# A decoder layer on eight cores: another order of all steps on every engine, the filler matmuls among them

## The chip, the cores and the metric

The kernel runs on all eight cores of one Trainium2 chip. Each core does an eighth of the batches and exchanges nothing with the others. The metric is the device time of one execution in microseconds (us), taken from the slowest core. Less is better.

## What is computed

One pre-norm decoder layer on `x`, 64 batches of 64 positions by 256 features, in float32: gated self-attention with 16 heads of 16 features, cross-attention to `ctx_2048` (same shape) with 8 heads, and a mixture of 8 experts of which each token uses 2. Cut to what matters:

```python
def attn(h):                       # 16 heads of 16; S = 64
    q, k, v = (heads(h @ W.T + b) for W, b in ((Wq, bq), (Wk, bk), (Wv, bv)))
    scores = einsum('bhqd,bhkd->bhqk', q, k) / 4
    truth   = sigmoid(truth_gate) * 0.01 * norm(k, axis=-1)
    logp    = log_softmax(scores)
    entropy = -sum(exp(logp) * logp, axis=-1)
    balance = sigmoid(balance_gate) * entropy / log(S) * 0.1
    order   = sigmoid(order_gate) * arange(S) / S * 0.05
    justice = sigmoid(justice_gate) * (mean(scores, -1) - scores) * 0.1
    harmony = -sigmoid(harmony_gate) * 0.1 * mean(abs(scores[..., 1:] - scores[..., :-1]), -1)
    p = softmax(scores - truth + balance + order + justice + harmony)
    return concat(einsum('bhqk,bhkd->bhqd', p, v)) @ Wo.T + bo

def xattn(q, kv, gamma):           # 64 positions are split in 8 heads of 8; attends over the 256 features
    qh, kh = q.reshape(B, 8, 8, 256), kv.reshape(B, 8, 8, 256)
    sm = softmax(einsum('bhdq,bhdl->bhql', qh, kh) / sqrt(8))
    return gamma * einsum('bhql,bhdl->bhdq', sm, kh).reshape(B, 64, 256)

def ffn(x):                        # top 2 of 8 experts, 256 -> 128 -> 256
    logits = x @ router_w.T
    w, idx = softmax of top_k(logits, 2)
    expert_out = einsum('enf,efd->end', silu(x @ w1) * (x @ w2), w3)
    return sum over the two chosen experts of w * expert_out

x = x + attn(layernorm(x))
x = x + xattn(layernorm(x), ctx_2048, gamma)
x = x + ffn(layernorm(x))
```

## The kernel before

**Tiles and steps.** A core has 8 batches. Two batches make a tile of 128 rows, so there are four tiles, numbered 0 to 3 (`u` or `k`). The self-attention and the experts go by tile; the cross-attention goes by batch `b` (0 to 7) and head `h` (0 to 7). "`row_max0(1)`" below means the step `row_max0` for tile 1.

**Self-attention of a tile.** VectorE (DVE) takes the statistics of x and normalises it (`normalise_x`, L1290, out `xhat`); TensorE (PE) transposes it (`transpose_x`, L503) and ScalarE (ACT) copies the result to `hT` (L813). PE projects (`project_qk` L514, `project_v` L526; `project_bv` L492 for the bias, which waits for the weights `wvo`), ACT copies to `qT`, `kT`, `ksq` (L826 to L830) and `vblk` (L845, the step `values`). PE forms the scores (L540) and the norms of the keys (`norms`, L553). ACT copies the scores to `s_sb`, half by half (`evacuate_scores0` and `1`, L854). DVE takes row maxima per half (`row_max0`, `row_max1`, L1333), subtracts them (L1341, out `dd`), takes differences of neighbours (L1348); ACT takes exponentials of them (`exp_plain` L870, `exp_scaled0` and `1` L861); PE transposes the exponentials (L560) and multiplies by the values (`times_v`, L568, L576), DVE divides (`attended`, L1394), PE projects out (`project_out`, L582) and DVE adds x (`residual1`, L1400). The result is x1. GpSimd (POOL) does several of the elementwise steps of tiles 1 to 3. The buffers `s_sb`, `e` and the PSUM banks are shared by the tiles, so a step of tile 1 also waits until tile 0 has left them.

**Self to cross.** DVE normalises x1 (the square root comes from ACT, `rsqrt_x1`, L784) to `q_tile` (L1412) and splits it in three bfloat16 parts whose sum is the float32 value (`q_part`, L1416 to L1421). They go through DRAM to get another layout: `store_q(u)` (L419, three transfers) and `load_q(b)` (L431, 288 KB, into `qs`). The context is split in the same way: `context_hi` (ACT L905), `context_rest` (POOL), `context_mid` (ACT L909), `context_lo`; then `store_k(u)` (L400) and `load_k(u)` (L413, three transfers of 192 KB into `ks`).

**Cross-attention of a batch.** PE forms the scores of a head once only to find their maxima (`cross_scores`, L594), DVE reduces them (`cross_max`, L1425, 64 of them). The maxima of a batch are split (`split_max`), transposed by PE (`transpose_max`, L607), copied by ACT (`evacuate_max`, L923, out `mT`), and written as extra rows under `qs` by `load_m(b)` (L436), a DMA. Then PE forms the scores again, now less their maxima (`cross_probs`, L621), ACT exponentiates (`cross_exp`, L916), PE sums with the values (`cross_sums`, L635), and the result goes through DRAM (`store_o` L441, `load_nd` L451) to `residual2` on POOL or DVE. Then the tile is normalised again and goes through the router and the experts (PE L681, L691, L701, L711; ACT L960, L976; DVE L1497, L1506) to `store_out`.

**Fillers.** `keep_clock` (L486) is a matmul of zeros, 128 by 512 in bfloat16, that nobody reads. There are 32 of them among the steps of PE, all in the first part of the program; they are printed as `S<-y_out`, since the zeros lie in the buffer of the output.

**What sets the order.** Each engine, and the queue of transfers that SyncE (SP) issues, has one list of instructions that it goes through in order. The list comes from the table `START`: for each step it holds a slot number per tile, batch or head. Each engine's block runs over the slots and emits what is due in each; within one slot the order of the lines in the block decides. The numbers are positions in a queue, not times. What makes an instruction wait is its semaphores, and these waits are in the steps themselves:

```python
def due(slot, step):
    return [i for i, start in enumerate(START[step]) if start == slot]
...
            for slot in range(SLOTS):
                for u in due(slot, "store_q"):
                    store_q(u)
                for b in due(slot, "load_q"):
                    load_q(b)
...
```

Of the kernel before, what the change touches and what calls it, by code (L numbers as in the profile page):

```python
# [23 lines left out]
class Link:  # L24
# [44 lines left out]
    "subtract_max0": [13, 18, 27, 46],
    "row_max1": [12, 23, 37, 64],  # L70
    "differences": [14, 24, 31, 47],
    "subtract_max1": [15, 20, 30, 50],
    "row_abs": [16, 25, 49, 70],
    "row_sum": [17, 21, 34, 77],
    "row_z": [18, 27, 50, 79],
    "row_sed": [22, 31, 56, 85],
    "attended": [26, 35, 61, 91],
    "stats_x1": [30, 41, 67, 98],
    "queries": [32, 34, 51, 100],
    "identity16": [38],  # L80
# [18 lines left out]
    "evacuate_qk0": [2, 14, 34, 57],
    "evacuate_qk1": [4, 16, 35, 59],  # L100
    "context_hi": [5, 15, 26, 43],
    "values": [12, 28, 38, 79],
    "context_mid": [11, 25, 50, 88],
    "order_weights": [8],
    "evacuate_scores0": [9, 19, 40, 62],
    "evacuate_scores1": [10, 20, 42, 67],
    "exp_plain": [17, 32, 49, 77],
    "exp_scaled0": [18, 27, 45, 68],
    "exp_scaled1": [22, 39, 48, 78],
    "evacuate_probs0": [23, 31, 47, 73],  # L110
    "logs": [21, 37, 58, 94],
    "evacuate_probs1": [24, 41, 51, 84],
    "row_weight": [30, 44, 65, 103],
    "evacuate_aT": [33, 46, 70, 109],
    "residual1": [29, 39, 66, 96],
    "rsqrt_x1": [36, 52, 75, 118],
    "query_hi": [None, 54, 80, 121],
    "query_mid": [None, 55, 82, 122],
    "evacuate_max": [56, 76, 86, 99, 120, 132, 145, 156],
# [6 lines left out]
    "evacuate_sums": [74, 96, 112, 119, 142, 149, 169, 174],
    "inverse_den": [107, 130, 157, 176],
    "rsqrt_x2": [115, 140, 165, 178],
    "evacuate_xnT": [117, 148, 175, 180],
    "second_weight": [123, 154, 179, 181],  # L130
# [1517 lines left out]
```

How the kernel before makes its waits and increments, by code:

```python
    def __call__(self, ins):  # L30
        ins.then_inc(self.sem, 1)
        self.n += 1
        self.eng.wait_ge(self.sem, self.n)
# [1 line left out]
    def mark(self, ins):  # L35
        ins.then_inc(self.sem, 1)
        self.n += 1
# [2 lines left out]
    def until(self, k):  # L40
        self.eng.wait_ge(self.sem, k)
# [348 lines left out]
            def load_ones(u):  # L390
                sp.wait_ge(ones_done, 1)
                sp.wait_ge(ks_cleared, 2 * u + 2)
                sp.dma_start(ks[MAX_ROW:P, 2 * u:2 * u + 2, :, :].rearrange("p b h c -> p (b h) c"),
                             minus_ones[:].unsqueeze(1).to_broadcast([PARTS, 2 * HX, D])).then_inc(ones_in[u], 16)
# [1 line left out]
            def store_k(u):  # L397
                sp.wait_ge(cp_ready, u + 1)
                for i in range(PARTS):
                    sp.dma_start(kp_dram[u, :, i].rearrange("d h c -> h d c"), cp[:, u % 2, i, :]).then_inc(kp_stored[u], 16)
# [1 line left out]
            def load_k(u):  # L402
                sp.wait_ge(kp_stored[u], 16 * PARTS)
                b0 = 2 * u % RING
                if u >= RING // 2:
                    sp.wait_ge(st_ready, 2 * HX * (u - RING // 2 + 1))
                else:
                    sp.wait_ge(ks_cleared, 2 * u + 2)
                a = kp_dram[u]
                row = 2 * HX * D
                for i in range(PARTS):
                    sp.dma_start(ks[i * PARTS * DX:(i + 1) * PARTS * DX, b0:b0 + 2, :, :].rearrange("p b h c -> p (b h c)"),
                                 bass.AP(a.tensor, a.offset, [[row, PARTS * DX], [1, row]])).then_inc(k_loaded[u], 16)
```

## Time and profile before

| | |
|---|---|
| time, median of three runs | 173.13 us (171.64, 173.13, 174.61) |
| the profiled execution | 174.2 us, its slowest core's span 172.4 us |
| spans of cores 0 to 7 | 166.4, 172.4, 165.7, 171.2, 167.2, 170.5, 166.5, 169.6 us |
| mean granted clock of cores 0 to 7 | 0.979, 0.950, 0.989, 0.950, 0.980, 0.970, 0.979, 0.980 |
| busy on the slowest core | TensorE 155.2, VectorE 125.6, ScalarE 110.9, GpSimd 75.0 us |

All rows below are of one profiled execution. Its time was 174.2 us; 1.8 us of that lie outside the slowest core's span. The clock is TensorE's as a share of full speed (2.4 GHz), so 0.50 in a row is its lower level, 1.2 GHz. The cores run the same program on data of the same size, and still differ by 6.7 us: the even ones end at 165.7 to 167.2 us, the odd ones at 169.6 to 172.4 us.

### The profile page before, as it was taken

The numbers are of one execution on the slowest core, as the hardware profiler recorded it, in microseconds if no ns is written. First come the engines' busy times: TensorE is split into PE (matmuls) and PEld (weight loads), VectorE is DVE, ScalarE is ACT, GpSimd is POOL, SyncE is SP. The second block draws the span as 40 slices with busy tenths as digits, with TensorE's granted clock in tenths as the row PEclk, the third lists the DMA queues.
The fourth block names the chain that finished last, engine by engine and source line by source line (L and its number), as shares of the span: only waits on it lengthen the run. The fifth ranks groups of instructions, "written<-read, shape, count | busy, mean of one in ns | idle before, by whom it ended". The sixth has DMA issues, their size and how long they took to land.

```text
span 172.4 us, 3478 instructions; the slowest of 8 cores (165.7 to 172.4 us)
## 1 busy us (share of the span) xinstructions
PE 155.2 (90%) x1180; PEld 99.0 (57%) x1180; DVE 125.6 (73%) x327; ACT 110.9 (64%) x264; POOL 75.0 (44%) x138
## 2 busy tenths in 40 slices
PE   6988769977669968999999999999999999999993
PEld 2565547955625844676455544767654665355772
DVE  5947999648959878999998999689576501667230
ACT  4166999388373278798879577757687863834420
POOL 8965498947657958789821310440001000000000
PEclk9999997599785699999999999999999999999999
DMA  3899950251272025602424625001200000000000
GB/s 52 289 298 293 344 179 0 49 139 36 60 165 62 0 49 166 156 24 68 131 50 124 178 73 167 11 4 58 71 30 3 0 10 28 0 0 0 0 30 30
DMA packets 9987, 14.77 MB, mean 86 GB/s; under 512 B 1793, under 2 KB 8337, under 8 KB 9297
## 3 DMA queue, kind: packets, MB, share of 16 engines
q1 hardware_dynamic: 9969, 14.55, 29.8%
q8 instruction: 9, 0.15, 0.4%
q14 instruction: 9, 0.07, 0.1%
HBM read 11.49 MB, written 2.88 MB: 83 GB/s over the span
## 4 chain that ended last, share of the span: by engine, by line
PE 61%; DMA 13%; ACT 9%; DVE 8%; issue 4%; SPq 3%; POOL 0%; POOLq 0%; ACTq 0%; DVEq 0%
PE L L711 8%; PE T L621 8%; PE S L594 7%; PE O L635 7%; DMA qs<-q_parts 6%; PE L L691 5%; PE L L514 4%; DMA wvo<-in_wvo 4%; PE L L681 3%; DMA q_parts<-q_part 2%; DVE mx L1425 2%; PE T L691 2%; PE S L681 2%; PE L L701 2%; PE L L582 2%
## 5 line engine op out<-in xcount | busy, mean ns | idle before, releaser
L1425 DVE TENSOR_REDUCE mx<-S 128x2 f32<-128x512 f32 x64 | 41.7, 685 | 7.8 <-PE S L594 7.4
L916 ACT ACTIVATE pr<-T 128x512 f32<-128x512 f32 x64 | 36.0, 594 | 7.2 <-PE T L621 6.4
L594 PE MATMUL S<-ks,qs 125*128 125x256 bf16 x128 | 23.9, 284 | 2.8 <-DVE mx L1425 1.2
L621 PE MATMUL T<-qs,ks 128*128 128x256 bf16 x128 | 22.3, 274 | 1.7 <-DMA qs<-mT 1.2
L594 PEld LDWEIGHTS S<-ks,qs 125*128 125x128 bf16 x128 | 11.0, 102 | 12.1 <-DVE mx L1425 5.6
L635 PE MATMUL O<-pr,vaug 128*32 128x256 f32 x256 | 16.9, 385 | 0.1
L621 PEld LDWEIGHTS T<-qs,ks 128*128 128x128 bf16 x128 | 10.7, 97 | 9.9 <-DMA qs<-mT 3.3
L711 PE MATMUL L<-w,e 128*128 128x256 f32 x64 | 15.1, 381 | 0.2 <-ACT e L976 0.2
L711 PEld LDWEIGHTS L<-w,e 128*128 128x128 f32 x64 | 11.8, 190 | 2.8 <-issue 1.0
L691 PE MATMUL L<-w,xnT 128*128 128x512 f32 x24 | 11.6, 606 | 0.7 <-ACT s_sb L960 0.7
L486 PE MATMUL S<-y_out 128*128 128x512 bf16 x32 | 10.0, 437 | 1.3 <-POOL y_out L1053 1.3
L681 PE MATMUL L<-w,xnT 128*128 128x512 f32 x24 | 11.1, 600 | 0.0
L635 PEld LDWEIGHTS O<-pr,vaug 128*32 128x32 f32 x256 | 6.8, 109 | 6.6 <-ACT pr L916 2.2
L976 ACT ACTIVATE e<-L 128x512 f32<-128x512 f32 x8 | 4.7, 596 | 7.6 <-PE L L701 7.6
L1098 POOL TENSOR_TENSOR dif_ed<-e,dd 128x1024 f32<-128x1024 f32 x4 | 9.4, 2361 | 0.2 <-ACT e L870 0.2
L514 PE MATMUL L<-hT,wqk 128*128 128x128 f32 x48 | 9.4, 377 | 0.1
L514 PEld LDWEIGHTS L<-hT,wqk 128*128 128x128 f32 x48 | 8.9, 286 | 0.7 <-ACT hT L813 0.6
L1155 POOL CAST mp<-mx 128x16 bf16<-128x16 f32 x6 | 1.2, 197 | 16.2 <-DVE mx L1425 16.1
L1497 DVE SCALAR_TENSOR_TENSOR e<-s_sb,wt,L 128x128 f32<-128x128 f32 x24 | 6.7, 343 | 1.2 <-issue 1.2
L1506 DVE TENSOR_TENSOR y_out<-L,x_tiles 128x256 f32<-128x256 f32 x4 | 1.7, 423 | 7.7 <-PE L L711 7.6
L1085 POOL TENSOR_TENSOR dd<-s_sb,rows 128x512 f32<-128x512 f32 x6 | 6.3, 1042 | 1.8 <-DVE rows L1333 1.8
L691 PEld LDWEIGHTS L<-w,xnT 128*128 128x128 f32 x24 | 4.1, 190 | 4.8 <-issue 2.9
(214 smaller groups left out, 329.6 us busy)
## 6 DMA issues: line engine op xcount, KB each, us to landing
w<-in_w SPq DMA_DIRECT2D x3, 1024.0 KB, 14.0
ks<-k_parts SPq DMA_DIRECT2D x12, 192.0 KB
qs<-q_parts SPq DMA_DIRECT2D x8, 288.0 KB
k_parts<-c_part SPq DMA_DIRECT2D x12, 64.0 KB, 2.9
q_parts<-q_part SPq DMA_DIRECT2D x12, 64.0 KB, 2.0
o_scratch<-o_sb SPq DMA_DIRECT2D x6, 128.0 KB, 2.1
num_den<-o_scratch SPq DMA_DIRECT2D x12, 64.0 KB
x_tiles<-in_x SPq DMA_DIRECT2D x4, 128.0 KB, 7.8
```

What stands on the lines that cost most here:

```text
L486: nc.tensor.matmul(S0[:, 0:columns], zeros[:, 0:P], zeros[:, P:P + columns], start=True, stop=True)
L514: last = nc.tensor.matmul(b1[:, (2 * n + m) * P:(2 * n + m + 1) * P], wqk[:, n, kc, m * P:(m + 1) * P], hT[:, kc, :, 0, :], start=kc == 0, ...
L594: last = nc.tensor.matmul(s_bank[h % 2][:, qc * D:(qc + 1) * D], qs[0:MAX_ROW, b % RING, HEADS[h], qc * P:(qc + 1) * P], ks[0:MAX_ROW, b % ...
L621: last = nc.tensor.matmul(t_bank[h % 2][:, lc * D:(lc + 1) * D], ks[:, b % RING, HEADS[h], lc * P:(lc + 1) * P], qs[:, b % RING, HEADS[h], ...
L635: last = nc.tensor.matmul(O[32 * j:32 * j + 4 * DX, 0:D], vaug[:, b, lc, j, 2 * DX * hf:2 * DX * hf + 4 * DX], pr[:, hf, j, lc, :], start= ...
L681: last = nc.tensor.matmul(g_bank(k, i)[:], xnT[:, k % 2, kc, :], w1[:, kc, i * HALF:(i + 1) * HALF], start=kc == 0, stop=kc == KC - 1)
L691: last = nc.tensor.matmul(v_bank(k, i)[:], xnT[:, k % 2, kc, :], w2[:, kc, i * HALF:(i + 1) * HALF], start=kc == 0, stop=kc == KC - 1)
L711: last = nc.tensor.matmul(L2[:, 0:D], hhT[:, e, :], w3[:, e, :], start=e == 0, stop=e == E - 1)
L916: nc.scalar.activation(pr[:, h // 4, h % 4, :, :].rearrange("p l q -> p (l q)"), t_bank[h % 2][:], ACT.Exp, scale=SCALE_X).then_inc(exp_do ...
L1098: tt(ed[:], e1[:], dd[:, u % 2], ALU.mult).then_inc(ed_ready, 1)
L1425: nc.vector.tensor_reduce(mx[:, b, 2 * HEADS[h]:2 * HEADS[h] + 2], s_bank[h % 2][:].rearrange("p (c l) -> p c l", c=2), AX_X, ALU.max).the ...
L1497: ins = nc.vector.scalar_tensor_tensor(out=hh[:, n * P:(n + 1) * P], in0=sg[:, n * P:(n + 1) * P], scalar=wt[:, k % 2, n:n + 1], in1=vb[:, ...
```

## The change

Only the numbers in `START` change. Every engine gets its steps in another order, and the 32 fillers get other places. No instruction, buffer, wait or table of engines changes. A few lines of the diff, of which a reader can see no more than that positions move:

```diff
-    "normalise_x": [2, 7, 10, 24],
+    "normalise_x": [2, 7, 12, 24],
-    "row_max0": [11, 20, 33, 58],
+    "row_max0": [10, 20, 33, 58],
...
-        16, 18, 19, 20, 22, 23, 27, 28, 32, 35, 36, 37, 40, 41, 44, 53,
+        16, 17, 18, 20, 21, 22, 24, 25, 26, 27, 28, 37, 38, 40, 45, 47,
```

What stands on the engines in a row shows more. In these lists a row is a line of the kernel, its operation, output and inputs with shapes, and how often it stands there in a row.

ScalarE, where the scores of tile 1 are copied and the exponentials of tile 0 taken. Before:

```order
L905 ACTIVATE c_part<-c_tiles 128x256
L826 ACTIVATE qT<-T,smalls 128x128
L828 ACTIVATE kT<-T,bkm,smalls 128x2x64 x2
L830 ACTIVATE ksq<-T,smalls 128x128
L870 ACTIVATE e<-dd 128x1024
L861 ACTIVATE e<-dd,coef 128x512
L854 ACTIVATE s_sb<-T 128x512 x2
L885 ACTIVATE rows<-rows 128x16
```

And after:

```order
L826 ACTIVATE qT<-T,smalls 128x128
L828 ACTIVATE kT<-T,bkm,smalls 128x2x64 x2
L830 ACTIVATE ksq<-T,smalls 128x128
L905 ACTIVATE c_part<-c_tiles 128x256
L861 ACTIVATE e<-dd,coef 128x512
L870 ACTIVATE e<-dd 128x1024
L909 ACTIVATE c_part<-c_rest 128x256
L861 ACTIVATE e<-dd,coef 128x512
L845 ACTIVATE vblk<-O 64x2x4x16 x4
L854 ACTIVATE s_sb<-T 128x512
L876 ACTIVATE pT<-L,coef 128x512 x2
```

The copy `s_sb<-T` of tile 1's scores stood behind two exponentials of tile 0; it now also stands behind `context_hi(1)` (L905), `context_mid(1)` (L909), `exp_scaled1(0)` (the second L861) and `values(1)` (L845), and its second half behind `pT`, the copy of tile 0's transposed exponentials.

The queue of transfers (SP), from the first load of keys and queries to the first `load_m`. Before:

```order
L413 DMA ks<-k_parts 24x4096 x3
L419 DMA q_parts<-q_part 16x8x256 x3
L431 DMA qs<-q_parts 72x1x2048
L413 DMA ks<-k_parts 24x4096 x3
L431 DMA qs<-q_parts 72x1x2048
L436 DMA qs<-mT 3x16x128
L419 DMA q_parts<-q_part 16x8x256 x3
```

And after:

```order
L400 DMA k_parts<-c_part 16x8x256 x3
L419 DMA q_parts<-q_part 16x8x256 x3
L431 DMA qs<-q_parts 72x1x2048 x2
L413 DMA ks<-k_parts 24x4096 x3
L400 DMA k_parts<-c_part 16x8x256 x3
L436 DMA qs<-mT 3x16x128
L419 DMA q_parts<-q_part 16x8x256 x3
```

`load_q(1)` now stands ahead of `load_k(1)` instead of behind it, and `store_k(2)` has come ahead of `load_m(0)`.

The same queue later, where the last queries are loaded. Before:

```order
L431 DMA qs<-q_parts 72x1x2048
L451 DMA num_den<-o_scratch 64x1x256 x2
L431 DMA qs<-q_parts 72x1x2048
L436 DMA qs<-mT 3x16x128
L455 DMA out_x<-y_out 128x256
```

And after:

```order
L431 DMA qs<-q_parts 72x1x2048
L451 DMA num_den<-o_scratch 64x1x256 x4
L436 DMA qs<-mT 3x16x128
L431 DMA qs<-q_parts 72x1x2048
L441 DMA o_scratch<-o_sb 128x256
```

The last L431, `load_q(7)`, stood ahead of `load_m(5)` (L436) and now stands behind it.

The fillers (L486 on TensorE): before, 17 stand ahead of `transpose_x(0)`, 3 behind it, 2 behind `project_qk(0)`, 2 behind `transpose_x(1)`, and the other eight behind the scores of tile 0. After, 19 stand ahead of `transpose_x(0)`, 3 behind it, 5 behind `project_qk(0)`, and the other five behind the scores of tile 0.

Beside these: on ScalarE `values(0)` moves ahead of `evacuate_hT(1)` (L813), and on VectorE the row maxima of tile 0 (L1333) move into the middle of `normalise_x(2)` instead of behind it. In the second half of the program most steps change places with a neighbour or two.

## Rows read from the trace of the kernel before

**Rows 1.** The page: span, busy time, granted clock in 40 slices, the group of L486.
```profile
span 172.4 us, 3478 instructions; the slowest of 8 cores (165.7 to 172.4 us)
...
PE 155.2 (90%) x1180; PEld 99.0 (57%) x1180; DVE 125.6 (73%) x327; ACT 110.9 (64%) x264; POOL 75.0 (44%) x138
...
PEclk9999997599785699999999999999999999999999
...
L486 PE MATMUL S<-y_out 128*128 128x512 bf16 x32 | 10.0, 437 | 1.3 <-POOL y_out L1053 1.3
```

**Rows 2.** All cores: span and mean granted clock.
```profile
core 0: 166.4 us, clock 0.979
core 1: 172.4 us, clock 0.950
...
core 3: 171.2 us, clock 0.950
core 4: 167.2 us, clock 0.980
```

**Rows 3.** Stretches of core 0: us, PE, PEld, DVE, ACT, POOL busy, PEclk, DMA, GB/s.
```profile
20.00:30.00 10.00, 7.30 (x93) 4.96 (x91) 9.93 (x12) 9.62 (x27) 8.86 (x15) 1.00 0.42 145
...
60.00:70.00 10.00, 9.77 (x81) 6.21 (x81) 9.59 (x22) 8.54 (x21) 8.48 (x16) 1.00 0.53 136
```

**Rows 4.** The chain that ended last, core 3: start us, us, what.
```profile
41.35 7.13 DMA qs<-q_parts
...
58.76 0.79 SPq L436
```

**Rows 5.** The same chain, core 0.
```profile
45.90 0.42 DVE x_tiles L1400
...
53.92 2.29 DMA qs<-mT
```

**Rows 6.** Instructions in time, core 0, TensorE: start us, us, what.
```profile
18.29 0.58 PE L553 MATMUL L<-smalls,ksq 128*128 128x8 f32 x4 [0.39 <-ACT vblk L845]
...
45.65 0.64 PE L594 MATMUL S<-ks,qs 125*128 125x256 bf16 x2
```

**Rows 7.** Instructions in time, core 0, ScalarE.
```profile
20.17 0.43 ACT L905 ACTIVATE c_part<-c_tiles 128x256 bf16<-128x256 f32 x1
...
22.60 0.76 ACT L861 ACTIVATE e<-dd,coef 128x512 f32<-128x512 f32 x1
23.43 1.09 ACT L854 ACTIVATE s_sb<-T 128x512 f32<-128x512 f32 x2
...
28.29 0.87 ACT L845 ACTIVATE vblk<-O 64x128 f32<-64x128 f32 x4
...
35.14 0.20 ACT L784 ACTIVATE ln<-ln 128x1 f32<-128x1 f32 x1
```

**Rows 8.** Instructions in time, core 0, VectorE.
```profile
24.24 0.67 DVE L1333 TENSOR_REDUCE rows<-s_sb 128x8 f32<-128x512 f32 x1
...
33.81 0.42 DVE L1400 TENSOR_TENSOR x_tiles<-L,x_tiles 128x256 f32<-128x256 f32 x1 [0.22 <-PE L L582]
...
36.77 0.53 DVE L1412 TENSOR_SCALAR q_tile<-x_tiles,stats,ln 128x256 f32<-128x256 f32 x1
```

**Rows 9.** Instructions in time, core 0, issues of the DMA queue.
```profile
41.38 0.84 SPq L431 DMA_DIRECT2D qs<-q_parts  x1
...
98.48 0.77 SPq L431 DMA_DIRECT2D qs<-q_parts  x1
104.52 0.80 SPq L436 DMA_DIRECT2D qs<-mT  x1
```

**Rows 10.** Core 0, TensorE, later in the program.
```profile
109.82 0.61 PE L594 MATMUL S<-ks,qs 125*128 125x256 bf16 x4
```

**Rows 11.** Stretches of core 1, columns as in Rows 3.
```profile
28.50:30.00 1.50, 1.50 (x7) 1.24 (x8) 1.47 (x2) 1.42 (x7) 1.26 (x5) 0.50 0.00 0
```

**Rows 12.** The chain, core 1, where the first group of the attention ends.
```profile
36.59 0.44 DVE x_tiles L1400
```

More of the change, by code:

```diff
@@ L66 @@
     "add_value_bias": [6],
-    "read_norms": [19, 28, 36, 76],
-    "row_max0": [11, 20, 33, 58],
[L69 to L80, printed above, removed]
+    "read_norms": [19, 23, 49, 74],
@@ L81 @@
+    "row_max0": [10, 20, 33, 58],
+    "subtract_max0": [13, 17, 27, 47],
+    "row_max1": [11, 25, 36, 64],
+    "differences": [14, 24, 33, 48],
+    "subtract_max1": [15, 20, 32, 50],
+    "row_abs": [16, 26, 48, 70],
+    "row_sum": [17, 22, 34, 77],
+    "row_z": [18, 28, 53, 81],
+    "row_sed": [21, 31, 56, 85],
+    "attended": [27, 35, 61, 91],
+    "stats_x1": [30, 40, 67, 99],
+    "queries": [32, 35, 52, 101],
+    "identity16": [37],
     "cross_max": [
[4 rows of a table removed]
-    ],
-    "residual2": [94, 68, 138, 144],
@@ L96 @@
+    "hidden1": [113, 139, 153, 155],
+    "centre_x2": [64, 123, 142, 147],
     "residual3": [126, 143, 156, 157],
-    "rsqrt_x": [0, 3, 6, 13],
+    "rsqrt_x": [0, 3, 8, 13],
     "evacuate_hT": [1, 7, 29, 53],
[L99 to L119, printed above, removed]
+    "evacuate_qk0": [2, 14, 35, 57],
@@ new lines @@
+    "evacuate_qk1": [4, 15, 36, 58],
+    "context_hi": [5, 16, 28, 44],
+    "values": [6, 21, 41, 79],
+    "context_mid": [11, 19, 47, 86],
+    "order_weights": [9],
+    "evacuate_scores0": [10, 22, 40, 62],
+    "evacuate_scores1": [12, 25, 42, 68],
+    "exp_plain": [18, 32, 50, 78],
+    "exp_scaled0": [17, 27, 45, 69],
+    "exp_scaled1": [20, 34, 49, 77],
+    "evacuate_probs0": [23, 30, 48, 73],
+    "logs": [26, 39, 60, 96],
+    "evacuate_probs1": [24, 38, 52, 82],
+    "row_weight": [31, 43, 66, 103],
@@ L120 @@
+    "evacuate_aT": [33, 46, 70, 107],
+    "residual1": [29, 38, 66, 98],
+    "rsqrt_x1": [37, 51, 76, 118],
+    "query_hi": [None, 54, 80, 120],
+    "query_mid": [None, 55, 83, 122],
+    "evacuate_max": [56, 75, 88, 99, 121, 131, 145, 157],
     "cross_exp": [
[4 rows of a table removed]
-    ],
[L126 to L130, printed above, removed]
[4 rows of a table added]
+    ],
@@ L138 @@
         0, 1, 2, 3, 4, 5, 6, 7, 8, 9, 10, 11, 12, 13, 14, 15,
-        16, 18, 19, 20, 22, 23, 27, 28, 32, 35, 36, 37, 40, 41, 44, 53,
+        16, 17, 18, 20, 21, 22, 24, 25, 26, 27, 28, 37, 38, 40, 45, 47,
     ],
-    "transpose_x": [17, 26, 43, 65],
-    "project_qk": [21, 30, 47, 69],
-    "project_bv": [24],
-    "project_v": [25, 33, 50, 100],
-    "scores": [29, 34, 51, 80],
-    "norms": [31, 46, 55, 110],
-    "transpose_probs0": [38, 45, 57, 92],
-    "transpose_probs1": [39, 52, 60, 103],
@@ L149 @@
-    "times_v": [42, 54, 73, 114],
-    "transpose_att": [48, 56, 91, 145],
-    "project_out": [49, 58, 95, 151],
+    "transpose_x": [19, 31, 43, 66],
+    "project_qk": [23, 33, 48, 69],
+    "project_bv": [29],
+    "project_v": [30, 35, 52, 100],
+    "scores": [32, 36, 53, 79],
+    "norms": [34, 42, 55, 106],
+    "transpose_probs0": [39, 46, 57, 93],
+    "transpose_probs1": [41, 51, 62, 103],
+    "times_v": [44, 54, 74, 111],
+    "transpose_att": [49, 56, 92, 145],
+    "project_out": [50, 58, 95, 154],
@@ L199 @@
+    "query_rest": [None, 37, 53, 66],
+    "query_lo": [None, 41, 55, 67],
+    "load_ones": [0, 2, 3],
+    "store_k": [1, 5, 10, 26],
+    "load_k": [4, 9, 15, 28],
+    "store_q": [6, 12, 19, 31],
+    "load_q": [7, 8, 13, 14, 21, 22, 32, 36],
+    "load_m": [11, 16, 20, 24, 30, 35, 38, 43],
+    "store_o": [17, 23, 27, 29, 37, 39],
+    "load_nd": [18, 25, 33, 34, 41, 42],
+    "store_out": [40, 44, 45, 46],
 }
```

79 lines of the change are left out of this document (36 added, 43 removed), and 32 rows, old and new, of the table START.

## The prediction, made before the changed kernel was run

> **What bounds the kernel now.** I read the page first: TensorE is busy 155.2 of 172.4 us, and its clock falls in two places, at the very start and in the slices from about 39 to 60 us [rows 1]. Then the cores: the even ones end five us before the odd ones, at a mean clock of 0.98 against 0.95 [rows 2]. Since all run the same program, what sets the time is something that goes well on cores 0 and 4 and badly on 1 and 3.
>
> The stretches split the program in two. From 20 to 30 us VectorE and ScalarE are full (9.93 and 9.62 of 10) while TensorE is not (7.30); from 60 us on TensorE is (9.77 of 10) [rows 3]. The first half is a chain over many engines, the second is TensorE's. The seam is `load_m(0)`, the first transfer of maxima. On core 0 it is issued at 53.92 and the core ends at 166.4, which is 112.5 later; on core 3 it is issued at 58.76 and the end is 171.2, 112.4 later [rows 2, 4, 5]. So the second half is the same length on a quick and on a slow core, and the span is the time of `load_m(0)` plus 112.5. For the slowest core, 172.4, this puts `load_m(0)` near 59.9.
>
> What makes core 3 late: it issues `load_q(0)` at 41.35, core 0 at 41.38, but there the transfer takes 7.13 and lands at 48.48 [rows 4], while on core 0 the first matmul that reads it runs at 45.65 [rows 6], so there it took at most 4.27. Core 0's first group of attention ends its chain at 45.90 with tile 1's `residual1` [rows 5]. Core 1 is late for another reason: its `residual1(0)` runs at 36.59 [rows 12] where core 0's runs at 33.81 [rows 8], 2.78 later, and the clock of core 1 was at its lower level, 0.50, at 28.5 to 30 us [rows 11].
>
> **The change part by part.** First what moves ahead of the critical steps of tile 0.
>
> ScalarE, ahead of `s_sb` of tile 1. That copy starts at 23.43 on core 0 [rows 7]. In front of it come `context_hi(1)`, which stood earlier (no cost here), and newly `context_mid(1)`, `exp_scaled1(0)` and `values(1)`. The first is of the size of the `c_part` row, 0.43, the second of that of `exp_scaled0`, 0.76, the third is 0.87 [rows 7]: together 2.1. Against that ScalarE gains 0.39 earlier, the wait of `norms(0)` for `vblk`, since `values(0)` now stands ahead of `hT(1)` [rows 6]. The rest, 1.7, is an upper bound, since durations of neighbours on ScalarE overlap by a tenth or so each; I take 1.4, so the copy starts at 24.8. Both halves take 1.09 [rows 7], one 0.55, so the first half lands at 24.0 before and at 25.4 now. Its reader began at 24.24, so 0.2 of the slip is slack. `row_max0(1)` on VectorE moves from 24.24 to about 25.4 [rows 8].
>
> VectorE is full in that stretch [rows 3], so this would be no loss if other work filled it. It does in part: `normalise_x(2)` gives its place to the row maxima of tile 0, and `row_sed(0)` to `row_sum(1)`. But the row maxima stand first now and wait for `s_sb` of tile 0, and nothing behind them can pass. That costs 0.5 to 0.9 of backlog, part of the same 1.2. I take 1.0 for what reaches `residual1(0)`: 33.81 becomes 34.8 [rows 8].
>
> From there to `load_q(0)` lies the chain `rsqrt_x1(0)` at 35.14 [rows 7], `q_tile` at 36.77 [rows 8], the three stores, and the load at 41.38 [rows 9]. In the new order `rsqrt_x1(0)` stands behind one more exponential, which I put at 0.1 (34.8 is 1.0 late, ScalarE would reach it 1.1 to 1.5 late). So `load_q(0)` is issued at about 42.5, 1.1 later.
>
> On core 0 this does not yet set the first cross scores, since tile 1 does (45.90 [rows 5]). Tile 1 slips by less, about 0.55 as I estimate it, half of tile 0's: its `values(1)` and one exponential of tile 0 come earlier now, so less stands ahead of its own exponentials. `load_q(0)` lands at 42.5 + 4.27 = 46.8 at the latest, tile 1 ends at 46.45; the first `cross_scores` go from 45.65 [rows 6] to about 46.5, 0.8 late. Of this `transpose_max(0)` gives back 0.2 to 0.3, since it now stands ahead of `cross_scores(1, 1)`. On core 3, where the load decides, the whole 1.1 goes through, less the same 0.2. The sum for `load_m(0)`: between 0.5 and 1.1, and I take **+0.9**, nearer to the cores where the load decides, since these are the slowest.
>
> Fillers. The 32 take 0.437 on average [rows 1], most of them at the lower clock; at the higher one the same columns take about half, 0.22. Two more stand ahead of `transpose_x(0)` and cost up to 0.9 if TensorE and not x is what is late there. Three more stand behind `project_qk(0)`, in a place where TensorE waits for the weights `wvo` for a time that has no row here: nothing if the wait covers them, 0.7 if it doesn't. Two that stood behind `transpose_x(1)` and three later ones are gone and give 0.4 to 1.1 back. I take 0 to 0.1 as the net, inside the sum above, since ScalarE and not TensorE is full from 20 us on [rows 3]. The fillers after 13 us are fewer, five for eight; what that does to the clock is a rival below, as no row shows it.
>
> The queue of transfers. `load_q(1)` ahead of `load_k(1)`: nothing waits for either before `load_q(0)`'s scores are through, and both are issued long before the seam. `store_k(2)` ahead of `load_m(0)`: its parts, which ScalarE and GpSimd have made while it was idle, are ready before `load_m(0)`, so it costs nothing; if the context of tile 2 were later than 53.9, `load_m(0)` would wait behind it. `load_q(7)` behind `load_m(5)`: its issue goes from 98.48 to 105.4 at the earliest, behind the 0.80 of `load_m(5)` at 104.52 [rows 9]. It is first read by `cross_scores(7, 0)` near 109.8 [rows 10], now 110.7. With loads of 4.3 to 7.1 and the 0.9 of slip, it lands between 110.6 and 113.4: a stall from nothing to 2.7. As the queue is quiet there, I take nothing.
>
> The rest of the second half stays TensorE's: same matmuls, neighbours changed, and the last experts wait in the same manner; ±0.3.
>
> The sum: 172.4 + 0.9 = 173.3 of span, and with the 1.8 outside it 175.1 in such an execution. The profiled one (174.2) lay 1.1 above the median of 173.13. On the median's scale it is 173.13 + 0.9 = **174.0**.
>
> One rule is weighed here. The first `load_q` took 7.13 on core 3 and at most 4.27 on core 0 [rows 4, 6], with `load_k(1)` issued right behind it on both. The Trainium skill, DMA: Bandwidth & Descriptors, section Queues, rings and completion order, says that on each DMA engine descriptors are consumed in the order of the ring, though a later one may finish its write first. By it, what is issued behind `load_q(0)` can't hold it up much, and the swap gives nothing; the sum stays. Core 0's row agrees with that, core 3's neither way.
>
> **The rivals.**
>
> A, the odd cores get quick loads. If what made `load_q(0)` slow on core 3 is `load_k(1)`, three transfers of 192 KB right behind, then with `load_q(1)` (288 KB) there the load lands as on core 0, TensorE doesn't idle and its clock stays up. The slowest core would then be like core 4: 167.2 + 0.9 = 168.1, 4.3 under 172.4, so 173.13 − 4.3 = 168.8. For it: that is the one difference of the two kinds of core [rows 2, 4]. Against: core 0 has the same `load_k(1)` behind its load and is quick.
>
> B, slower: the clock. With fewer fillers in the middle and ScalarE and VectorE a microsecond later, TensorE idles more between 20 and 35 us, and the slowest core gets one more stretch at 0.50, as core 1 had at 28.5 [rows 11]. Its price there was 36.59 − 33.81 = 2.8 [rows 8, 12], on top of 0.9: 173.13 + 3.7 = 176.8. It decides if a core that is slow for its load also falls in that stretch. Against: the fillers that went stood where TensorE also had real work within a microsecond.
>
> C, slower: `load_q(7)` lands late, as worked out above, 1.5 in the middle and 2.7 at most: 175.5, up to 176.7. Against: 4.3 was enough on core 0 at a busier time.
>
> D, no difference: VectorE's and ScalarE's slips are absorbed where the chain waits for something else, as tile 1 absorbs a part on core 0. Then 173.1.
>
> **How the numbers follow.** The forecast has 0.47, D 0.20, A 0.14, B 0.14, C 0.05. About 2% is what a measurement of this kernel can tell from no change: under 169.7 or over 176.6. The likeliest is 174.0. The range: A lies at 168.8 and B at 176.8; to leave out no more than 2 in 10 it goes from 170.5, past the middle of the way to A (whose 0.14 stay outside with a little of D), to 177.2, just over B. Faster by over 2% is A, 0.14. Slower is most of B with the far end of C, 0.13. The rest, 0.73, is within 2%.
>
> **What would show it.** In the profile after: `s_sb` of tile 1 on core 0 near 24.8 instead of 23.43; `row_max0(1)` near 25.4; `residual1(0)` near 34.8; `load_q(0)` near 42.5; `load_m(0)` near 54.8 on core 0 and near 60.8 on the slowest core; the end 112.5 after it on all. TensorE full at 60 to 70 as before. The wait of `norms(0)` for `vblk` gone. No wait for `qs` at `cross_scores(7, 0)`. Right for A: the odd cores with `load_q(0)` under 5 us and a clock of 0.98. Right for B: 0.50 between 20 and 35 us on the core that ends last. The prediction is wrong if the 112.5 changes by more than half a microsecond, or if the slips of ScalarE don't reach `residual1(0)`.

## The result: 1.8% slower, where 0.5% was forecast

| | before | changed |
|---|---|---|
| median of four runs | 173.87 us | 176.22 us |
| lowest and highest | 171.64, 174.61 | 174.97, 177.71 |
| ratio | | 1.018, 95% interval 1.010 to 1.026 |

The changed kernel is slower by 1.0 to 2.6%. The forecast was 174.0 us, 0.9 above before; the measured rise is 2.35 by the medians and about 3.1 by the ratio. The direction was right and the time lies in the range, but the rise is about three times as large as the sum of the prediction. Executions in which the cores of one die ran slower, or which came out over 1.5% above the fastest of their kernel, are left out of the ratios here and below, and the profiled one of the changed kernel (177.71 us) is among them, so I read from it what all its cores show, and check sizes on the kernels of the experiments.

The page of the changed kernel, the lines that answer to [rows 1]:

```profile
span 175.9 us, 3477 instructions; the slowest of 8 cores (168.9 to 175.9 us)
...
PE 156.2 (89%) x1180; PEld 100.4 (57%) x1180; DVE 127.4 (72%) x327; ACT 110.1 (63%) x264; POOL 74.6 (42%) x138
...
PEclk9999569659969999999978999999999999999999
...
L486 PE MATMUL S<-y_out 128*128 128x512 bf16 x32 | 10.2, 455 | 1.3 <-POOL y_out L1053 1.3
```

The work is the same. The row of the clock is lower in the slices from 18 to 26 us, at 31 to 40, at 48 to 53 and once more at 88 to 97. The two pages are of different cores, 6 here and 1 in [rows 1]; the row of before was full at 18 to 26, at 35 to 43 and from 60 us on, but not at 26 to 34 or at 43 to 60. The cores, to be read against [rows 2]:

```profile
core 0: 171.4 us, clock 0.950
core 1: 168.9 us, clock 0.960
core 2: 173.7 us, clock 0.951
core 3: 171.3 us, clock 0.960
...
core 6: 175.9 us, clock 0.942
```

Before, half of the cores ended at 165.7 to 167.2 us and half at 169.6 to 172.4. Here none ends before 168.9. In the other three executions of the changed kernel the quickest core still ended at 165.6 to 166.4, so quick cores are not gone, but there are fewer: over all four, six of 32 cores ended before 167.5, against 56 of 144 in eighteen executions of the kernel before that were timed beside e1_pool. So the change did not hit the slow cores, as the prediction had it; it made most of the quick ones slow.

TensorE of core 0 from 17 us on, changed kernel (start, duration, instruction, and in brackets the idle time before it and its cause):

```profile
17.22 0.69 PE L503 MATMUL T<-ident,xhat 128*128 128x128 f32 x2 [2.27 <-DVE xhat L1290]
17.83 2.40 PE L540 MATMUL L<-kT,qT 32*64 32x128 f32 x32
20.16 3.78 PE L514 MATMUL T<-hT,wqk 128*128 128x128 f32 x16
```

and the same instructions before:

```profile
13.64 0.44 PE L503 MATMUL T<-ident,xhat 128*128 128x128 f32 x2
...
14.44 1.47 PE L540 MATMUL L<-kT,qT 32*64 32x128 f32 x32
15.85 2.05 PE L514 MATMUL T<-hT,wqk 128*128 128x128 f32 x16
```

`transpose_x(1)` runs 3.58 us later. TensorE waits 2.27 for its input, and then the same sixteen matmuls of L514 take 3.78 instead of 2.05. The stretches of core 0 show the clock under it (columns as in [rows 3]):

```profile
14.00:16.00 2.00, 0.95 (x5) 0.50 (x3) 1.93 (x3) 1.37 (x6) 2.00 (x3) 1.00 0.95 280
16.00:18.00 2.00, 0.78 (x6) 0.46 (x10) 1.93 (x5) 0.06 (x1) 2.00 (x3) 0.75 0.96 311
18.00:20.00 2.00, 1.89 (x32) 1.32 (x32) 0.56 (x3) 0.98 (x5) 0.47 (x2) 0.50 0.97 324
```

TensorE is less than half busy from 14 to 18 us; then its clock is at 0.50. What it waits for is one instruction of VectorE, `normalise_x(1)`. VectorE of core 0, then of core 3, changed kernel:

```profile
14.62 2.54 DVE L1290 TENSOR_SCALAR xhat<-x_tiles,stats,ln 128x256 f32<-128x256 f32 x1
```

```profile
14.37 3.43 DVE L1290 TENSOR_SCALAR xhat<-x_tiles,stats,ln 128x256 f32<-128x256 f32 x1
```

Before, on core 0:

```profile
13.18 0.41 DVE L1290 TENSOR_SCALAR xhat<-x_tiles,stats,ln 128x256 f32<-128x256 f32 x1
```

Two things happened to it. It was issued 1.44 us later, and it took six to eight times as long. What stands beside it is GpSimd. Core 3, changed kernel:

```profile
14.31 0.67 POOL L1201 TENSOR_TENSOR c_rest<-c_tiles,c_part 128x256 f32<-128x256 f32 x1
14.92 0.95 POOL L1060 MEMSET ks<- 128x1024 f32 x1
15.81 1.84 POOL L1057 MEMSET qs<- 128x1024 f32 x2
17.62 0.49 POOL L1075 TENSOR_TENSOR vaug<-vT,ones 128x128 f32<-128x128 f32 x1
```

`xhat` begins at 14.37, just after `c_rest`, and ends at 17.80, just after the third clearing. On core 0 it ended at 17.16, behind the second of three. The duration of the VectorE instruction grows without a bracket: the row names VectorE as busy, and no semaphore is waited for. That it is a wait for GpSimd shows in the profiles of all kernels of this case: `xhat(1)` took 0.41 us on all 84 cores where `c_rest` began 0.19 us or more behind it, and longer on all 28 where `c_rest` began earlier than that: 0.76 to 0.89 where `c_rest` was alone (five cores of e10_clears), 1.61 to 1.77 with `c_rest` and one clearing (six cores of e1_pool among them), 2.54 to 2.69 with two clearings and 3.39 to 3.58 with three. Each clearing adds about 0.9, and takes 0.95 itself. The Trainium skill, SBUF — State Buffer, section Who interferes with whom, has a mechanism for this: VectorE and GpSimd share a pair of ports, and a `tensor_scalar` of VectorE in a two-port mode and a GpSimd instruction lock each other out for a whole instruction. The trace agrees in that the times go by whole instructions of GpSimd; no row shows which mode VectorE was in. VectorE also did not get in as soon as one GpSimd instruction was through, but waited through two to four that followed each other, and on five cores this was so although `xhat(1)` had begun 0.04 to 0.09 us ahead of `c_rest`.

From there the rest follows. On all eight cores `load_q(0)` is issued at 45.5 to 48.3 (before 40.9 to 44.4). Core 0, queue of transfers, against [rows 9] and the 53.92 of [rows 5]:

```profile
47.84 1.75 SPq L431 DMA_DIRECT2D qs<-q_parts  x2
...
60.28 0.80 SPq L436 DMA_DIRECT2D qs<-mT  x1
```

`load_m(0)` comes at 58.0 to 60.5 on all cores; before it came at 53.6 to 59.6. The latest of before and the latest now differ by 0.9, as forecast, but this is a coincidence: the forecast added 0.9 to every core, while in these two executions the odd ones went from 1.6 earlier to 2.5 later and the even ones came 4.5 to 6.4 later. From `load_m(0)` to the end it is 111.1 us on core 0 (before 112.5), and 110.9 to 112.3 on six cores; two lost more. On core 6 a load of queries was late and the clock fell afterwards:

```profile
88.83 0.39 PE L594 MATMUL S<-ks,qs 125*128 125x256 bf16 x2 [1.82 <-DMA qs<-q_parts]
```

```profile
86.00:88.00 2.00, 1.00 (x18) 0.24 (x6) 0.89 (x1) 1.61 (x6) 1.56 (x8) 1.00 0.63 180
88.00:90.00 2.00, 1.17 (x9) 0.71 (x9) 0.74 (x2) 0.14 (x1) 1.20 (x6) 0.98 0.26 82
90.00:92.00 2.00, 2.00 (x11) 1.04 (x10) 1.83 (x3) 1.42 (x4) 0.00 (x0) 0.50 0.03 6
```

That core took 115.4 for its second half. The kernel's time is the slowest of eight, and with most of them near 171 any such mishap sets it.

### The profile page after: what moved, and what is told of

It is laid out like the page before. It is cut to its first block, busy times and chain, and to the rows that moved or that the text cites. A ratio compares the mean times of both kernels' runs of the same rounds, so it can differ in the third digit from the quotient of the medians.

```text
span 175.9 us, 3477 instructions; the slowest of 8 cores (168.9 to 175.9 us)
## 1 busy us (share of the span) xinstructions
PE 156.2 (89%) x1180; PEld 100.4 (57%) x1180; DVE 127.4 (72%) x327; ACT 110.1 (63%) x264; POOL 74.6 (42%) x138
## 4 chain that ended last, share of the span: by engine, by line
PE 70%; DVE 8%; DMA 8%; ACT 7%; issue 3%; POOL 2%; SPq 1%; POOLq 0%; ACTq 0%; DVEq 0%
PE L L711 8%; PE O L635 7%; PE T L621 7%; PE L L691 6%; PE S L594 6%; PE L L681 5%; PE S L486 5%; PE L L514 4%; DMA qs<-mT 3%; DMA qs<-q_parts 3%; DVE mx L1425 3%; PE T L514 2%; PE S L681 2%; PE T L691 2%; DVE xhat L1290 2%
## 5 line engine op out<-in xcount | busy, mean ns | idle before, releaser
L621 PE MATMUL T<-qs,ks 128*128 128x256 bf16 x128 | 23.2, 279 | 2.3 <-DMA qs<-mT 1.7
L486 PE MATMUL S<-y_out 128*128 128x512 bf16 x32 | 10.2, 455 | 1.3 <-POOL y_out L1053 1.3
L514 PEld LDWEIGHTS L<-hT,wqk 128*128 128x128 f32 x48 | 7.1, 231 | 0.8 <-ACT hT L813 0.6
L514 PE MATMUL L<-hT,wqk 128*128 128x128 f32 x48 | 7.3, 315 | 0.1
L1333 DVE TENSOR_REDUCE rows<-s_sb 128x8 f32<-128x512 f32 x8 | 5.4, 679 | 2.5 <-ACT s_sb L854 2.3
```

The lines of the kernel that those rows point to most:

```text
L486: nc.tensor.matmul(S0[:, 0:columns], zeros[:, 0:P], zeros[:, P:P + columns], start=True, stop=True)
L514: last = nc.tensor.matmul(b1[:, (2 * n + m) * P:(2 * n + m + 1) * P], wqk[:, n, kc, m * P:(m + 1) * P], hT[:, kc, :, 0, :], start=kc == 0, ...
L621: last = nc.tensor.matmul(t_bank[h % 2][:, lc * D:(lc + 1) * D], ks[:, b % RING, HEADS[h], lc * P:(lc + 1) * P], qs[:, b % RING, HEADS[h], ...
```

## Experiments: what made the quick cores slow

Two theories. P: GpSimd's new order puts three clearings in a row where VectorE has `normalise_x(1)`. F: the fillers, 27 instead of 22 ahead of `project_bv`, push everything behind it, `xhat(1)` among it, since VectorE's `add_value_bias` waits for `project_bv` and stands ahead of `normalise_x(1)`. Five kernels took each away alone, both, or added one to the kernel before.

**GpSimd's order as before, in the changed kernel (e1_pool).** The first sixteen steps of GpSimd only:

```diff
-ks(0) qs(0) ks(1) vaug ks(2) qs(1) add_out_bias(0) context_rest(0) ks(3) qs(2) qs(3) cvalues(0) ...
+qs(0) ks(0) vaug qs(1) ks(1) ks(2) qs(2) add_out_bias(0) context_rest(0) ks(3) cvalues(0) ks(4) ...
```

(`ks(0)` stands for `clear_ks(0)`, and so on.)

> The changed kernel, with the first 16 steps of GpSimd (the clearings of qs and ks, vaug, the first context steps) in the order of before; the other four queues are those of the changed kernel. In the profile after, normalise_x(1) (VectorE L1290) took 2.54 us instead of 0.41 while GpSimd went through three instructions in a row, TensorE waited 2.3 to 3.2 us for it and its clock then fell to 0.50 at 17 to 23 us on every core. Theory P (GpSimd's new order is the cause): xhat(1) takes under 1.2, TensorE's wait ahead of transpose_x(1) falls under 1 us, the fall of the clock at 17 us is gone on most cores, load_q(0) is issued before 44.5, and the time is 173.5 to 174.5, as before. Theory F (the fillers alone are): xhat(1) is still late by 1.4 and GpSimd's instructions still stand in its way, the clock still falls, and the time stays near 176.

Measured: 170.55 us against 173.48, ratio 0.983 (0.977 to 0.989). `xhat(1)`, issued at 13.5 to 14.9, took 1.6 to 1.75 on six cores and 0.41 on two; `load_q(0)` at 41.7 to 44.3. TensorE waited 1.3 to 1.5 us ahead of `transpose_x(1)` on those six and its clock did not fall at 17 us on any. Theory P holds for the fall of the clock and for the time, but `xhat(1)` stayed above the 1.2 and the wait above the 1 us that it named, and the result is better than either theory had it. The changed kernel without this one part is faster than the kernel before.

**The fillers as before, in the changed kernel (e2_fill).**

```diff
-19 transpose_x(0) 3 project_qk(0) 5 project_bv project_v(0) transpose_x(1)   scores(0) ...
+17 transpose_x(0) 3 project_qk(0) 2 project_bv project_v(0) transpose_x(1) 2 scores(0) ...
```

(The numbers are fillers; those behind `scores(0)`, eight before and five in the changed kernel, go back to their places too.)

> The changed kernel, with the 32 fillers at the places of before (17, 3, 2, 2, 1, 3, 2, 1, 1), all else as changed. Theory F: project_bv, VectorE's add_value_bias behind it and xhat(1) come 1.44 us earlier, xhat(1) runs in GpSimd's pause and takes 0.4, so TensorE's wait of 2.3 to 3.2 us and the fall of the clock at 17 us are gone; load_q(0) near 42.5; the time is 173.5 to 174.5. Theory P: xhat(1) comes earlier but still waits for the clearings, above 1.5 us, and the time stays at 175 to 176.5.

Measured: ratio 0.978 (0.972 to 0.984), from the best executions only, 169.3 to 170.3. The median over all ten was 172.51, which is 0.6% under the 173.48 of the kernel before: in four of them one core or another ended at 171.4 to 171.7 and set a time of 173.2 to 173.5. So 0.978 is what this kernel gives when no core falls behind, not what it gives on the average. `xhat(1)` was issued at 12.8 to 13.2 and took 0.41 on all cores, although GpSimd kept the changed order. Core 0 of this kernel, VectorE and the queue of transfers:

```profile
24.97 0.69 DVE L1333 TENSOR_REDUCE rows<-s_sb 128x8 f32<-128x512 f32 x1
...
34.48 0.42 DVE L1400 TENSOR_TENSOR x_tiles<-L,x_tiles 128x256 f32<-128x256 f32 x1
...
37.44 0.41 DVE L1412 TENSOR_SCALAR q_tile<-x_tiles,stats,ln 128x256 f32<-128x256 f32 x1
```

```profile
41.66 1.75 SPq L431 DMA_DIRECT2D qs<-q_parts  x2
43.50 1.29 SPq L413 DMA_DIRECT2D ks<-k_parts  x3
51.34 2.13 SPq L400 DMA_DIRECT2D k_parts<-c_part  x3
53.87 0.80 SPq L436 DMA_DIRECT2D qs<-mT  x1
```

Theory F holds as well. The two work together: the fillers decide whether `xhat(1)` still gets ahead of `c_rest`, and GpSimd's order how long it waits if it doesn't. On core 0 here `c_rest` waited 0.40 for ScalarE's `context_hi(0)` and so began 0.35 behind `xhat(1)`:

```profile
13.43 0.67 POOL L1201 TENSOR_TENSOR c_rest<-c_tiles,c_part 128x256 f32<-128x256 f32 x1 [0.40 <-ACT c_part L905]
```

In the changed kernel `context_hi(0)` was done by the time, and `c_rest` began without a wait. The fillers are not the only thing that can make it late: in e6_noswap below, with the same fillers as here, one core of eight still met the clearings.

**Both as before (e3_both).**

> The changed kernel, with both the fillers and GpSimd's first 16 steps as before. What is left is what the prediction priced: the slip of ScalarE and VectorE at tile 1 (+0.9 at load_m(0)). If that was right: s_sb of tile 1 at about 24.8, load_q(0) near 42.5 on core 0, and, as the stretch from load_m(0) to the end was 1.3 shorter in the changed kernel, a time of 172.5 to 174. Rival: that gain of 1.3 was only a result of the late front, and the time is 174.

Measured: 172.92 us over four runs (169.94 to 173.69), and no ratio. `load_q(0)` at 41.0 on core 0, 41.0 to 43.5 on all; `load_m(0)` to the end 111.0 to 112.0. So the shorter second half is there with an early front too; it is not a result of the lateness. Whether putting back both gives more than putting back one is not shown. The slowest core, 170.7, had `load_m(0)` at 59.1 after further falls of the clock. On four of the eight cores the clock fell at 27 us for seven or eight, and these issued `load_q(0)` at 43.2 to 43.5; the other four had 41.0 to 41.4.

**GpSimd's changed order alone, in the kernel before (e4_before_pool).** The edit of e1_pool, the other way round.

> The kernel before, with GpSimd's first 16 steps in the changed order and nothing else. Theory P: xhat(1) of core 0, issued at about 13.2 as before, meets GpSimd's instructions and takes over 1.2 us; xhat(0) takes 2.0 instead of 0.53, as it then stands against the filling of vaug; the clock falls at 17 us on some cores; +1 to +2.5 us. Theory F: only xhat(0) gets longer, which 17 fillers hide; xhat(1) keeps 0.4; the same time as before within 0.7 us.

Measured: 173.11 us, ratio 0.999 (0.994 to 1.004). It is decided core by core. VectorE of core 4, then of core 0:

```profile
13.59 3.45 DVE L1290 TENSOR_SCALAR xhat<-x_tiles,stats,ln 128x256 f32<-128x256 f32 x1
```

```profile
12.82 0.41 DVE L1290 TENSOR_SCALAR xhat<-x_tiles,stats,ln 128x256 f32<-128x256 f32 x1
```

Two cores of eight came late enough to meet the clearings, took 3.45 and 3.58, had the fall of the clock at 17 us and issued `load_q(0)` at 47.0 and 47.5; the other six passed ahead of them. `xhat(0)` got longer too, 1.13 to 2.08 against 0.53 to 1.22, and `transpose_x(0)` ran at 6.89 at the earliest, against 6.31. The time did not rise; in the profile of the kernel before, cores were nearly as late for other reasons.

**The changed fillers alone, in the kernel before (e11_before_fill).** The edit of e2_fill, the other way round.

> The kernel before with the fillers at the places of the changed one (19, 3, 5, then 2, 1, 1, 1) and nothing else. It completes the pair with e4_before_pool. By the theory that both are needed: xhat(1) is issued at 13.5 to 14.6 and meets context_rest(0) and one clearing, 1.6 us as on core 7 of before; the clock stays up on most cores; load_q(0) between 42 and 45; +0.5 to +1.5 us. If fillers alone are enough to harm: xhat(1) over 2 us and +2.5 us.

Measured: 176.16 us against 174.35, ratio 1.011 (1.006 to 1.015). `xhat(1)` was issued at 13.5 to 14.7; on four cores it took 1.61 to 1.65, on four 0.41. Two of the first four had the fall of the clock at 17 to 21 us. The ratio rests on three of the ten executions (172.76, 174.81, 175.09), but the medians of all give the same. So the fillers alone cost about 1% in the kernel before. In the changed kernel the two together cost 3.5 to 4%, since with either taken away it is about 2% faster than before.

**Only the three clearings moved out of the way, in the changed kernel (e10_clears).**

```diff
-context_rest(0) ks(3) qs(2) qs(3) cvalues(0) context_lo(0) context_rest(1) ks(4) ks(5) entropy_terms(0)
+context_rest(0) cvalues(0) context_lo(0) context_rest(1) ks(3) qs(2) qs(3) ks(4) ks(5) entropy_terms(0)
```

> The changed kernel with the same three clearings of GpSimd moved behind context_rest(1) and nothing else, the fillers as changed. Theory P in its narrow form (VectorE's L1290 waits until GpSimd's instructions in a row are through): xhat(1), issued at 13.5 to 14.6, meets only context_rest(0) and cvalues(0), takes 0.4 to 1.3 us instead of 2.5 to 3.4, the clock stays up at 17 us, and the time is 170 to 171.5. Rival: it is the late issue of xhat(1) that matters, TensorE still idles for 1.5 us or more, the clock falls, and the time is 174 or more.

Measured: 174.37 us, ratio 1.002 (0.997 to 1.006). The first half of the theory held: `xhat(1)` took 0.41 to 0.89 on all cores and the clock stayed up at 17 us; it fell at 28 to 38 us instead, on all cores. The time did not follow, because the clearings now stood ahead of `entropy_terms(0)`. GpSimd of core 1:

```profile
21.84 0.67 POOL L1201 TENSOR_TENSOR c_rest<-c_tiles,c_part 128x256 f32<-128x256 f32 x1 [3.62 <-ACT c_part L905]
22.45 0.95 POOL L1060 MEMSET ks<- 128x1024 f32 x1
23.34 1.84 POOL L1057 MEMSET qs<- 128x1024 f32 x2
25.12 1.84 POOL L1060 MEMSET ks<- 128x1024 f32 x2
26.93 2.35 POOL L1098 TENSOR_TENSOR dif_ed<-e,dd 128x1024 f32<-128x1024 f32 x1
```

In e1_pool the same `dif_ed` began at 23.63 on that core. The chain of e10_clears runs through all of these rows, and `load_q(0)` came at 44.8 to 46.4. GpSimd is on the path of tile 0, which the prediction had not said. The same core had a pause of GpSimd from 18.2 to 21.8, ahead of `context_rest(1)`, which had room for them; that version was not tried.

## Experiments: the transfers, the second half and the clock

**load_q(1) ahead of load_k(1), alone, in the kernel before (e5_swap, and the same kernel timed again as e12_swap).** This is the mechanism of the prediction's rival A.

```diff
-store_q(0) load_q(0) load_k(1) load_q(1) load_m(0)
+store_q(0) load_q(0) load_q(1) load_k(1) load_m(0)
```

> The kernel before, with load_q(1) ahead of load_k(1) in the queue of transfers and nothing else. In the traces so far, the first cross scores began 4.2 to 5.5 us after the issue of load_q(0) on all cores of the kernels with this order, and 4.3 to 7.2 us after it in the two with the old one, and three of eight cores of before lost 3 to 5 us between load_q(0) and load_m(0). Theory A (the prediction's fast rival): what is issued behind load_q(0) holds it up; with the swap no core takes over 5.5, the stretch from load_q(0) to load_m(0) is under 13.5 on all, and the time is 169.5 to 171.5. Theory D: the spread comes from elsewhere, some cores still take 6 to 7, and the time is 173 to 174.

> The same kernel as e5_swap (before, with load_q(1) ahead of load_k(1)), timed again, as most timed executions of that call had the cores of a die at a granted clock of 0.83. Theory A: no core needs over 5.5 us from load_q(0) to the first cross scores, and the time is 1 to 2.5 us under before. Theory D: no difference within 0.7 us.

Measured: e5_swap gave two times that can be used (171.9 and 173.4) and no ratio. e12_swap: 173.32 us against 174.35, ratio 0.989 (0.985 to 0.994). From the issue of `load_q(0)` to the first cross scores it took 4.2 to 4.7 on all cores of the one and 4.0 to 5.3 of the other. Over all profiles: with the old order 15 of 40 cores needed more than 5.0 us and 10 of 40 more than 14 us from `load_q(0)` to `load_m(0)`; with the new one, the changed kernel and the other experiments, 3 of 72 and 3 of 72. The mechanism of rival A is real, and the swap is worth 1% by itself. This is what is left after a loss elsewhere: in both profiles the core that ended last had waited 1.5 and 1.7 us for a transfer of maxima at 72 us, and took 116.7 and 117.3 from `load_m(0)` to the end, where before had 112.0 to 113.0. TensorE of core 0, e12_swap:

```profile
72.62 0.39 PE L621 MATMUL T<-qs,ks 128*128 128x256 bf16 x2 [1.73 <-DMA qs<-mT]
```

What made that transfer late is open.

**load_k(1) ahead of load_q(1) again, in e2_fill (e6_noswap).**

> The kernel e2_fill (changed order, fillers as before) with load_k(1) ahead of load_q(1) again. Theory A: one to three cores take 5.5 to 7.2 from load_q(0) to the first cross scores, their clock falls a second time at 50 to 58 us, and the time is 171.5 to 173.5. Theory D: as e2_fill, 169.5 to 170.5.

Measured: 171.97 and 173.29 us, no ratio. Three cores took 5.0, 6.6 and 7.0 us from `load_q(0)` to the first cross scores. Core 7 of it, the queue of transfers and TensorE:

```profile
43.53 0.83 SPq L431 DMA_DIRECT2D qs<-q_parts  x1
44.46 1.44 SPq L413 DMA_DIRECT2D ks<-k_parts  x3
```

```profile
50.49 0.61 PE L594 MATMUL S<-ks,qs 125*128 125x256 bf16 x4 [2.34 <-DMA qs<-q_parts]
```

The wait was back on that core and on core 3. The slowest core was another one, core 4, whose `xhat(1)` was issued at 13.64 and took 2.56, in an otherwise good kernel. Whether that is also what sets the executions of e2_fill above 173 is not shown, since no trace of them is on record.

**The changed order from load_m(0) on, in the kernel before (e7_back).** Each queue keeps the order of before up to the first `load_m(0)` and what belongs to it, and has the changed one from there.

> The kernel before up to the first load_m(0) on each queue, and from there the changed order. It measures the second half alone. If the 1.1 to 1.3 us that load_m(0) to the end became shorter belong to the order of the second half, it is 111.2 on most cores here too (before: 112.0 to 113.0) and the time is about 1.2 below before. Rival: it came from the front (work done ahead of load_m(0) while the chain was late), then the stretch stays at 112.5 and the time at that of before.

Measured: 175.47 and 176.31 us, no ratio; slower than before by these. From `load_m(0)` to the end it took 113.2 to 115.8, where before had 112.0 to 113.0 and the changed kernel 110.9 to 111.7 on five cores. TensorE of core 4:

```profile
54.99 0.39 PE L594 MATMUL S<-ks,qs 125*128 125x256 bf16 x2 [1.48 <-DVE mx L1425]
...
64.51 0.61 PE L594 MATMUL S<-ks,qs 125*128 125x256 bf16 x4 [1.90 <-DMA qs<-q_parts]
```

Neither theory held. By these waits the second half of the new order doesn't fit the first half of the old one: a load of queries and a maximum come late here. The gain of about 1.2 us belongs to the order as a whole, and I can't say which of its moves makes it.

**Twelve more fillers in e2_fill (e8_more).**

```diff
+2 fillers ahead of transpose_x(2), 2 ahead of project_qk(2), 8 ahead of transpose_att(1)
```

> The kernel e2_fill with twelve more fillers (44 in all), two ahead of transpose_x(2), two ahead of project_qk(2) and eight ahead of transpose_att(1), all where TensorE waits for 0.75 to 2.4 us. If idle stretches of TensorE are what lets the clock fall, the falls at 26 to 34 us (two of eight cores of e2_fill) and at 42 to 48 us (all) are fewer or shorter, and the time is 168.5 to 169.5, the best so far. If the fillers stand in the way of the chain instead, load_q(0) is issued after 42.5 on the quick cores and the time is above 170.5.

Measured: 169.65 and 170.72 us, beside 170.35 and 172.58 of the kernel before; no ratio. The cores of the profile:

```profile
core 0: 166.4 us, clock 0.989
core 1: 165.2 us, clock 1.000
...
core 3: 163.8 us, clock 1.000
```

On two of eight cores the clock never fell after the start, and core 3 ended at 163.8, the earliest end of any core in the profiles. The fall that begins at 40 to 45 us on all cores of the kernel before and at 41 to 43 on those of e2_fill stayed on one core only; on four cores one came at 49 to 56 instead. By the best cores (163.8 against 164.7 in e2_fill) this is worth 0.9 us; the slowest core (168.9) still had a fall.

**All together (e9_best).** The fillers of e8_more and the moved clearings of e10_clears.

> A version put together from what the runs showed: the changed order, the fillers of before and the twelve more of e8_more (44 in all), and GpSimd's three clearings clear_ks(3), clear_qs(2) and clear_qs(3) moved behind context_rest(1), out of the way of xhat(1). If the collision of VectorE's normalise_x(1) with these clearings is what makes single cores late, no core's xhat(1) takes over 1.3, no core issues load_q(0) after 43.5, and the time is 168.5 to 170, 2% below before. If the late cores come from elsewhere (the landing of wvo, load_q(0)), it is 170 to 171.5 like e8_more.

Measured: 173.49 us against 174.35, ratio 0.997 (0.992 to 1.001). `xhat(1)` took 0.41 everywhere, but `load_q(0)` came at 44.7 to 46.0, for the reason that e10_clears shows on GpSimd. It is not the best version; by the ratios e1_pool (0.983) and e2_fill (0.978) are. e1_pool is the surer of the two, as all four of its executions lay at 170.0 to 171.4.

## Why the prediction was right in direction and short in size

That the time rose, and that it lies in the range, is luck as far as the forecast's own +0.9 goes: that term did not reach `load_m(0)` (below), and the rise came from terms that the prediction had at nothing or not at all.

What bounds the kernel: right, as far as it went. The end is still `load_m(0)` plus a nearly fixed stretch. But the sum was put on the slowest core of one execution, as if each core had a character. The cores of before swap their parts from run to run, and the time is the worst of eight draws. The changed kernel made late draws more frequent.

Two rows of before were misread or not looked at. The clock row of [rows 1] has no fall at the very start, where the prediction put one, and it has one in the slices from 26 to 34 us that the prediction left out of its two places. And one core of before already had the collision. VectorE of core 7, before:

```profile
14.31 1.61 DVE L1290 TENSOR_SCALAR xhat<-x_tiles,stats,ln 128x256 f32<-128x256 f32 x1
```

Its clock fell at 18 us and its `load_q(0)` was issued at 44.4, against 40.9 to 41.4 on six of the others. A look at this row on all cores would have shown what a later `xhat(1)` costs.

The term of the sum that failed first is the fillers: "I take 0 to 0.1 as the net, inside the sum above". On core 0 `transpose_x(0)` moved by 0.79 (7.31 to 8.10) and `xhat(1)` was issued 1.44 later (13.18 to 14.62). I counted on the wait for `wvo` to hide the three that stand behind `project_qk(0)`, and on full ScalarE to hide the rest from 20 us on, and didn't follow who waits for `project_bv`: VectorE's `add_value_bias`, with `normalise_x(1)` queued behind it, and through it `transpose_x(1)` and the scores. e11_before_fill gives the size of this term by itself: 1.1%, about 1.9 us.

A term that was missing: GpSimd's queue. The prediction moved through ScalarE, VectorE, TensorE and SP, and had nothing on the order of the clearings, since GpSimd was 44% busy [rows 1]. Together with the fillers it cost 2.1 to 3.0 us in VectorE on every core of the profile and then a fall of the clock: L514 took 3.78 instead of 2.05. Taking either away gives back 3.5 to 4% of the time (1.018 against 0.983 and 0.978).

ScalarE's slip: the mechanism was right, the size too large. In e2_fill, where `transpose_x(1)` runs at 13.55 as before (13.64), the copy `s_sb` starts at 24.34 instead of 23.43, `row_max0(1)` at 24.97 instead of 24.24, `residual1(0)` at 34.48 instead of 33.81 [rows 7, 8]: 0.91, 0.73 and 0.67, where 1.4, 1.2 and 1.0 were forecast. `load_q(0)` slipped by 0.28, not 1.1 [rows 9]. `load_m(0)` came at 53.87 against 53.92 [rows 5], so the whole term of +0.9 was nothing on this core. The forecast's main sum was thus wrong, and the rise came from the two terms above. The slip can still have cost something through the clock, see rival B.

The second half: "±0.3" was wrong. It became about 1.2 shorter on most cores, which is more than the half microsecond that the prediction had named as a sign of being wrong.

`load_q(7)` behind `load_m(5)` (rival C): it was issued at 110.0 on core 0 and TensorE's longest wait after 60 us was 0.4, so nothing was lost. `store_k(2)` ahead of `load_m(0)` cost nothing either: in e2_fill it is issued at 51.34 and is through at 53.5.

Rival A had 0.14 and named the right mechanism: with `load_q(1)` behind it, `load_q(0)` lands early on nearly all cores. In the changed kernel it could not show, since all cores were late for another reason. The row that I held against it, a quick core 0 with the same `load_k(1)` behind its load, only showed that the delay is not there on every core. The rule that I weighed, of the Trainium skill, DMA: Bandwidth & Descriptors, section Queues, rings and completion order, is that each DMA engine takes descriptors in the order of the ring. I drew from it that a later transfer can't hold up an earlier one much; the measured swap speaks against drawing that for a whole transfer.

Rival B had 0.14, and its 176.8 is nearer to the measured 176.22 than the forecast is. Its effect, an added stretch at the lower clock, came on all eight cores, and from 17 to 25 us, for the most part earlier than said. Its cause was a wait of 2.3 to 3.2 us of TensorE, after which the clock fell; e1_pool has the same few fillers behind 13 us and no fall at 17 us, so the missing fillers were not the cause there. But there was more of B than this. Falls that begin between 23 and 38 us are on 9 of 40 cores in the five kernels whose first half has TensorE's, ScalarE's and VectorE's order of before and its fillers (before, e4, e5, e7, e12), on 4 of 8 with the changed fillers (e11), on 14 of 24 with the changed order and the fillers of before (e2, e3, e6), and on 18 of 24 with both (the changed kernel, e1, e10). By these counts the new order and the new fillers each make such a fall more likely, as B had it, though the scatter is wide: e2_fill and e6_noswap are the same up to 41 us and have two and seven. What it costs in the kernel was not measured by itself.
